# Order of TensorE's work inside a step of layer 1: key/value projection and key transpose placed before the output projection

### What is the reference?

```python
qkv = x @ w_qkv                                  # (8, 128, 512) @ (512, 6144)
q = qkv[..., :4096].reshape(8, 128, 8, 4, 128)   # 8 groups of 4 heads
k = qkv[..., 4096:5120].reshape(8, 128, 8, 128)
v = qkv[..., 5120:].reshape(8, 128, 8, 128)
scores = einsum('bqhgd,bkhd->bhgqk', q, k) * 128 ** -0.5
attn = softmax(scores + bias)                    # causal, bias by distance
out = einsum('bhgqk,bkhd->bqhgd', attn, v).reshape(8, 128, 4096)
x = layernorm(x + out @ w_o)
```

### What does the change do?

In the steps of layer 1 that are neither the last four, nor one of the two that turn keys early, nor the one that projects keys and values early, `project_kv` of `s+2` and `turn_keys` of `s+1` are issued on TensorE between `weigh_values` and `project_out`. Before, the order behind `weigh_values` was `project_out`, `turn_keys`, `project_kv`. No other engine's stream changes, and neither do the waits inside these functions.

```diff
                 if live(g, b, -1):
                     weigh_values(a, g, b)
+                values_first = a == 0 and not last and not keys_first and not early_kv
+                if values_first and live(g, b, 2):
+                    project_kv(a, g, b)
+                if values_first and live(g, b, 1):
+                    turn_keys(a, g, b)
                 if not last and live(g, b, -2):
                     project_out(a, g, b)
...
-                if not keys_first and live(g, b, 1):
+                if not values_first and not keys_first and live(g, b, 1):
                     turn_keys(a, g, b)
                 if early_kv and a == 1:
                     project_kv(a, g, b, 1)
-                if live(g, b, 2) and not early_kv:
+                if live(g, b, 2) and not early_kv and not values_first:
                     project_kv(a, g, b)
```

### What did one profiled run look like?

One profiled execution on the slowest core, in us unless ns is written; L12 is line 12 of the kernel. 1 busy time (PEld: TensorE's weight loads), 2 busy tenths in 40 slices (PEclk: granted clock), 3 DMA queues, 4 the chain that ended last, 5 costly groups with the idle time before them and its releaser, 6 DMA issues.

```text
span 1532.1 us, 26124 instructions
## 1 busy us (share of the span) xinstructions
PE 1498.2 (98%) x8874; PEld 1309.1 (85%) x8874; DVE 890.3 (58%) x1634; ACT 882.6 (58%) x2945; POOL 550.8 (36%) x898
## 2 busy tenths in 40 slices
PE   8999999999999998999999999999999999999898
PEld 7888888888888887888888888888888888888666
DVE  5666666665666678445554454454544544456877
ACT  5545545455545465766666666666665666665552
POOL 1213222122313144434443444344434444343454
PEclk9999999999999999999999999999999999999999
DMA  5010102020110212001010010010100100003001
GB/s 213 15 63 15 62 14 75 0 75 19 57 49 26 75 42 69 15 1 56 15 41 15 14 55 14 0 55 14 52 2 14 55 14 0 28 1 115 21 0 56
DMA packets 20312, 58.27 MB, mean 38 GB/s; under 512 B 2507, under 2 KB 2507, under 8 KB 18083
## 3 DMA queue, kind: packets, MB, share of 16 engines
q1 hardware_dynamic: 20259, 57.60, 10.6%
HBM read 55.49 MB, written 2.10 MB: 38 GB/s over the span
## 4 chain that ended last, share of the span: by engine, by line
PE 88%; DVE 7%; ACT 1%; issue 1%; DMA 1%; POOL 0%; SPq 0%; POOLq 0%; DVEq 0%; ACTq 0%
PE ps L532 22%; PE ps L446 17%; PE ps L393 11%; PE ps L422 9%; PE ps L517 8%; PE ps L492 6%; PE ps L504 5%; PE ps L485 2%; PE ps L646 2%; PE ps L405 2%; PE ps L466 1%; DVE woL L883 1%; PE ps L487 1%; DMA rawq<-in_wq 1%; PE ps L651 1%
## 5 line engine op out<-in xcount | busy, mean ns | idle before, releaser
L1204 POOL TENSOR_TENSOR pr<-pr,rsum 128x128 f32<-128x128 f32 (+1 forms) x128 | 64.8, 506 | 552.8 <-DVE rsum L951 552.8
L532 PE MATMUL ps<-woH,OH 128*128 128x512 f32 x512 | 201.7, 394 | 8.9 <-DVE woL L883 4.5
L532 PE MATMUL ps<-woL,OH 128*128 128x512 f32 x512 | 200.0, 391 | 0.0
L532 PE MATMUL ps<-woH,OL 128*128 128x512 f32 x512 | 199.8, 390 | 0.0
L681 ACT ACTIVATE PH<-ps 128x512 fp32r<-128x512 f32 x192 | 107.8, 596 | 117.5 <-PE ps L504 117.5
L883 DVE TENSOR_TENSOR OL<-ps,OH 128x512 fp32r<-128x512 f32 x128 | 87.8, 686 | 135.2 <-ACT OH L681 135.2
L1206 POOL TENSOR_SCALAR pr<-pr,rsum 128x128 f32<-128x128 f32 (+1 forms) x384 | 157.6, 426 | 0.0
L746 ACT ACTIVATE pr<-sc_b,nmax 128x128 f32<-128x128 f32 x256 | 99.8, 391 | 87.4 <-DVE nmax L1004 87.4
L446 PE MATMUL ps<-wkH,xH 128*128 128x256 f32 x512 | 150.0, 293 | 0.0
L749 ACT ACTIVATE pr<-ps,nbias,qsc 128x256 f32<-128x256 f32 x256 | 141.3, 573 | 7.2 <-DVE nbias L1012 7.2
L446 PE MATMUL ps<-wkH,xL 128*128 128x256 f32 x512 | 144.7, 283 | 0.0
(11 more groups left out here) (162 smaller groups left out, 4396.2 us busy)
## 6 DMA issues: line engine op xcount, KB each, us to landing
rawq<-in_wq SPq DMA_DIRECT2D x64, 256.0 KB, 5.8
rawko<-in_wo SPq DMA_DIRECT2D x16, 1024.0 KB, 5.2
rawko<-in_wkv SPq DMA_DIRECT2D x16, 512.0 KB, 3.3
acc<-in_xT SPq DMA_DIRECT2D x8, 256.0 KB, 5.9
bias<-in_bias SPq DMA_DIRECT2D x8, 256.0 KB, 2.6
acc<-in_x SPq DMA_DIRECT2D x1, 2048.0 KB, 7.9
rawc<-in_cT SPq DMA_DIRECT2D x8, 256.0 KB, 2.8
out<-acc SPq DMA_DIRECT2D x8, 256.0 KB, 2.0
```

The lines of the kernel that those rows point to most:

```text
L532: mm = pe.matmul(ps[:, B_Y, :], l, r, start=h == 0 and i == 0, stop=h == HPG - 1 and i == 2)
```

### How fast was the old version?

| what | value |
|---|---|
| time, median of 3 | 1534.57 us (1533.24 to 1535.82) |
| span of the profiled execution | 1532.1 us |
| TensorE (PE) busy | 1498.2 us, 98% |
| VectorE (DVE) busy | 890.3 us, 58% |
| ScalarE (ACT) busy | 882.6 us, 58% |
| GpSimd (POOL) busy | 550.8 us, 36% |
| PE's share of the chain that ended last | 88% |
| granted TensorE clock, 60 to 600 us | 1.00 of full speed |

### What did the forecast say?

The prediction took layer 1 to be bound by TensorE and summed 56 x 1.3 + 58 x 0.55 - 4 = 101 us, with a little more for late softmax. It forecast 1637 us, range 1612 to 1662, slower at 0.96.

### Faster or slower?

The kernel now needs 6.7% more time.

The changed kernel takes 1636.99 us (median of 4, 1635.96 to 1638.7) against 1534.84 us (median of 4) for the one before: ratio 1.0669, 95% interval 1.0654 to 1.0684, 102 us slower. The page of the changed kernel: the span, busy time by engine, and the head of the chain that ended last.

The account below looks back on a forecast made before the run.

Parts of the forecast that it names:

- The second wait: Middle of 58 layer 1 steps: the key transpose, moved forward, waits for QL, leaving TensorE idle 0.55 us each.
- The first wait: End of 56 layer 1 steps: scores wait for low keys queued behind the residual sum, TensorE idle about 1.3 us each.
- The step that failed: Layer 1, in each of 7 groups: output projection starts later, so its woL wait comes back, 3 to 4 us.
- The way to no loss: Layer 1: if low keys did not queue behind the sum, QL would come in time; about 1531 us.

### Why was the prediction right?

**The main cause.** The prediction said that VectorE would hold TensorE up at the end of every step, and this is the larger part of the 102 us. The scores need the low keys (the low part of the fp32 keys, which VectorE subtracts); VectorE's stream has the residual sum (the output projection added to the running result) in front of them; and the sum needs the output projection, which the change made TensorE's last work before the scores. Before, 1.5 us of key/value matmuls lay over sum and low keys. After, the scores start 1.37 us behind the last output matmul where 0.23 us would do. With the low keys put in front of the sum on VectorE, and nothing else altered, the kernel took 1580.21 us instead of 1636.99: 57 us back. The Trainium skill, "TensorE: Matmul & The Clock Gate", section "Architectural detail: the array is 16× 32×32, not 1× 128×128", says that the queues of ScalarE and VectorE are strictly first in, first out. The trace agrees: the keys' high part was ready at 340.45, and VectorE, idle for 2.58 us ahead of the sum, began their low part at 343.53.

**The second wait.** The prediction said that the key transpose, moved forward, would wait for QL, the low queries that must leave its PSUM bank. It does, 0.42 us per step in the trace (339.38 to 339.80). Alone it shows when the low keys come first: steps of 9.56 us against 9.04 us. The two waits are separate, and neither hides the other. With only the wait for QL left (low keys first) the kernel is 46 us slower than before, some 16 of them in the steps that take in new weights; with only the wait for the low keys left (key transpose put back behind the output projection, 1596.87 us) it is 63 us slower. With both taken away, the transpose in the middle of the output projection and the low keys first, the kernel took 1536.71 us against 1534.23. So the projection's new place as such costs no more than these 2.5 us.

**Sizes.** The first wait was forecast at 1.3 us and is 1.14 (1.37 less 0.23); the second at 0.55 and is 0.42. Both forecasts allowed 0.2 us for a start behind a semaphore, an estimate that no run shows: the low keys end at 343.81 and the scores start at 343.87, QL ends at 339.75 and the transpose starts at 339.80. Some 0.2 us per step that the prediction did not have lies in TensorE's stream behind the two gaps: from the scores to the key/value matmuls it takes 4.87 us (333.07 to 337.94), where before the output projection followed the scores by 4.77 us (303.65 to 308.42); and the key/value matmuls, the transpose and the output projection together take 0.1 us more than their old order did. 1.14 + 0.42 + 0.2 = 1.76 us is the measured growth from 9.04 to 10.80 us; over 56 steps 99 us, beside a forecast of 101. That the forecast of 1637 us met the measured 1636.99 so closely is luck: these misses, and the one that follows, cancel.

**The step that failed.** The prediction gave 3 to 4 us back for the output projection's wait for woL (the low part of the output weights, split once per head group), since it would start later. That wait did vanish from TensorE's waits, but the step with the woL splits is still longer than its neighbours: 11.30 against 10.80 us, where before it was 9.76 against 9.04. QL is late in this step, and the transpose waits for it: QL starts 6.35 us behind the scores (300.15 to 306.50), in other steps 5.99 us. The woL splits of VectorE stand ahead of QL, but they were done at 306.23; QL came right behind ScalarE's high queries (QH, done at 306.47). ScalarE was late because it first made the high part of the same weights (woH, until 304.45): the exponentials of the softmax started at 304.35, though the maximum that they need was ready at 303.93. Only 0.2 us per group came back, 1.5 us in all. With the transpose put back behind the output projection, where QL holds nothing up, this step took 10.20 us, no longer than its neighbours. The timeline of that step in the changed kernel:

```profile
300.15 0.38 PE L485 MATMUL ps<-KHL,QH 128*128 128x256 f32 x1 [0.98 <-DVE KHL L888]
...
302.27 2.18 ACT L686 ACTIVATE woH<-rawko 128x512 fp32r<-128x512 f32 x4
...
303.25 0.68 DVE L1009 TENSOR_REDUCE nmax<-sc_b 128x4 f32<-128x512 f32 x1
303.85 2.38 DVE L888 TENSOR_TENSOR woL<-rawko,woH 128x512 fp32r<-128x512 f32 x2
...
304.35 0.39 ACT L751 ACTIVATE pr<-sc_b,nmax 128x128 f32<-128x128 f32 x1
...
305.90 0.57 ACT L686 ACTIVATE QH<-ps 128x512 fp32r<-128x512 f32 x1
...
306.50 0.69 DVE L1046 SCALAR_TENSOR_TENSOR QL<-ps,QH 128x512 fp32r<-128x512 f32 x1 [0.18 <-ACT QH L686]
...
307.25 0.33 PE L466 MATMUL ps<-ident,kraw 128*128 128x128 f32 x1 [0.64 <-DVE QL L1046]
```

**The way to no loss.** The prediction said that if the low keys did not queue behind the sum, QL would come in time and the kernel would take about 1531 us. As it stands that was wrong: with the low keys first and nothing else altered the kernel takes 1580.21 us, since the transpose still waits for QL. With the transpose moved into the output projection as well, it is 1536.71 us. Most of the 6 us still missing are the wait for woL, of which 0.1 us per group came back (9.65 against 9.76 us), the step with the split of the key/value weights (wkL), which grew by 0.25 us per group, and 0.04 us in each of the other steps (9.08 against 9.04 us).

### What carries over to other kernels?

When work is reordered on an engine that is full, ask for each piece that moves what it was covering: here the 1.5 us of key/value matmuls had been hiding a hand-over through two other engines. Read the streams of those engines in order as well: an engine that is 58% busy held the full one up, because it had placed an operation that waits for the moved work in front of one that the next work needs. A piece that must wait for a long chain (here the transpose for QL) belongs where enough independent work lies both before and after it, as in the middle of the output projection.

### What was not expected of the hardware?

VectorE and GpSimd each make two of the four splits of the output weights (woL). VectorE's two (128x512, both inputs in SBUF) took 2.38 us when they began just before the two of GpSimd, and 3.17 us when they began 0.36 us after them (358.91 against 358.55, in the kernel with the low keys put in front of the residual sum); a like split of query weights took 0.68 us with GpSimd idle. The GpSimd pair in its turn took 3.38 us when it began second, in the kernel before, and 2.99 us when it began first. So a shift of some tenths of a microsecond moved 0.8 us onto VectorE, and in that step it lay on TensorE's path: the key transpose waited 1.66 us for the low queries (QL), which stand behind these splits on VectorE. The Trainium skill, "SBUF — State Buffer", section "Who interferes with whom", says that a VectorE instruction with two SBUF inputs contends with a GpSimd instruction that reads SBUF, and that the order of issue decides which one waits. The trace agrees with both, as these four durations show.
